# Scores on four row strips, decay products over 128 rows, slot-major second expert layer

### What is the reference?

```python
# attention: q = layernorm(x), k = v = ctx, per head
csum = cumsum(log_sigmoid(ftilde))
Dtilde = where(tril, csum[:, None] - csum[None, :], -inf) + itilde
D = exp(Dtilde - max_d)
Ctilde = (qh @ kh.T) * D / TAU
Htilde = Ctilde @ vh / (max(|Ctilde.sum(-1)|, exp(-max_d)) + 1e-6)
x = x + group_norm(Htilde)
# experts, xn = layernorm of layernormed x
dispatch, combine = softmax over tokens, softmax over slots, of logits
slot_in = einsum("bnd,bnes->besd", xn, dispatch)
h = gelu(einsum("besd,edh->besh", slot_in, w1) + b1)
slot_out = einsum("besh,ehd->besd", h, w2) + b2
out = x + einsum("besd,bnes->bnd", slot_out, combine)
```

### Which lines change?

Scores are taken straight from `QKT`, one product per head over that head's 32 rows, head r of a group of four on row strip r and into PSUM bank r; the copies into `QZ` are gone, and `args`, `scores` and `pv` now follow one another chunk by chunk. `GROW` and `MROW` have 128 rows, of which 4 carry data and 124 are zero, and `args` reads all 128. The second expert layer gives each batch's slots directly as rows, four experts' pairs on four column strips of 32; the copies and `soT` are gone.

```diff
-        QZ = sb("QZ", [P, 2, HPC, NC, DC, P])
-        MROW = sb("MROW", [RB + 4, H, SEQ], F32R)
-        GROW = sb("GROW", [RB + 4, H, SEQ], F32R)
+        MROW = sb("MROW", [P, 2, H, SEQ], F32R)
+        GROW = sb("GROW", [P, 2, H, SEQ], F32R)
...
# GpSimd, ahead of the batches and at batches 0, 1, 3 of its first loop
-            pool.memset(MROW[:].bitcast(F32), 1.0).then_inc(rows_one, 1)
+            pool.memset(GROW[:, 0].bitcast(F32), 0.0).then_inc(rows_zero, 1)
+            pool.wait_ge(rows_zero, 1)
+            pool.memset(GROW[0:4, 0].bitcast(F32), 1.0).then_inc(rows_one, 1)
...
-                    pool.memset(QZ[:, 0], 0.0).then_inc(qz_zero, 1)
...
                 if b == 1:
-                    pool.memset(QZ[:, 1], 0.0).then_inc(qz_zero, 1)
+                    pool.memset(MROW[:, 1].bitcast(F32), 0.0).then_inc(rows_zero, 1)
                 if b == 3:
-                    pool.memset(GROW[:].bitcast(F32), 1.0).then_inc(rows_one, 1)
+                    pool.memset(GROW[:, 1].bitcast(F32), 0.0).then_inc(rows_zero, 1)
+                    pool.wait_ge(rows_zero, 3)
+                    pool.wait_ge(mrow_zero, 1)
+                    pool.memset(MROW[0:4].bitcast(F32), 1.0).then_inc(rows_one, 2)
+                    pool.memset(GROW[0:4, 1].bitcast(F32), 1.0).then_inc(rows_one, 1)
...
# TensorE, args
-                        mm = pe.matmul(PS[:, 4 + k % 2, j * P:(j + 1) * P], GROW[RB * (b % 2):RB * (b % 2) + 4, h, c * P:(c + 1) * P],
-                                       MROW[RB * (b % 2):RB * (b % 2) + 4, h, c * P:(c + 1) * P], start=False, stop=(j == 3))
+                        mm = pe.matmul(PS[:, 4 + k % 2, j * P:(j + 1) * P], GROW[:, b % 2, h, c * P:(c + 1) * P],
+                                       MROW[:, b % 2, h, c * P:(c + 1) * P], start=False, stop=(j == 3))
...
-            def scores(b, c, hh):
...
-                pe.matmul(PS[:, 2 * c + hh, :], QKT[:, NC * b + c, DC + hh, :],
-                          QZ[:, b % 2, :, c, hh, :], start=True, stop=True).then_inc(s_ps, 1)
+            def scores(b, c):
+
+                t = NC * b + c
+                if t == 0:
+                    pe.wait_ge(qk_sb, NT)
+                    pe.wait_ge(row_step, 9)
+                else:
+                    pe.wait_ge(c_sb, t)
+                for hh in range(DC):
+                    for r in range(HPC):
+                        rows = slice(HD * r, HD * r + HD)
+                        mm = pe.matmul(PS[:, r, hh * P:(hh + 1) * P], QKT[rows, t, DC + hh, :],
+                                       QKT[rows, t, hh, :], start=True, stop=True)
+                mm.then_inc(s_ps, 1)
...
             for b in range(NB):
-                more = b + 1 < NB
                 for c in range(NC):
-                    for half in range(2):
...
+                    nb, n = divmod(NC * b + c + 1, NC)
+                    if nb < NB:
+                        args(nb, 2 * n, 2 * n + 2)
+                        scores(nb, n)
+                    pv(b, c, 0)
+                    if b == 2 and c == 1:
+                        rows_transposes(1)
+                    pv(b, c, 1)
                     if c == 0:
-                        if not more:
-                            p_xnT(0)
                         apply(b)
-                if more:
+                if b + 1 < NB:
                     state(b + 1)
+            p_xnT(0)
...
-            def soT(b):
...
+            def slot_out(b):
+                if b == 0:
+                    pe.wait_ge(ed_sb, NB)
                 if b >= 2:
                     pe.wait_ge(so_sb, b - 1)
                 for k in range(EC):
-                    for c in range(DC):
-                        tr = pe.transpose(PS[:, 2 + b % 2, k * D + c * P:k * D + (c + 1) * P],
-                                          SOT[:, c, b, k * EPC:(k + 1) * EPC, :].rearrange("p e s -> p (e s)"), ident[:])
-                tr.then_inc(soT_ps, 1)
+                    for j in range(4):
+                        p = 4 * k + j
+                        if b == 0 and j == 0:
+                            pe.wait_ge(hid_sb, 2 * k + 2)
+                        mm = pe.matmul(PS[32 * j:32 * j + 32, 2 + b % 2, k * D:(k + 1) * D], HSZ[:, b, p, :], W2[:, p, :],
+                                       start=True, stop=True)
+                mm.then_inc(so_ps, 1)
...
-            soT(0)
+            slot_out(0)
             for b in range(NB):
                 if b + 1 < NB:
-                    soT(b + 1)
+                    slot_out(b + 1)
                 comb(b)
...
# VectorE
             dve.memset(WZ[:], 0.0).then_inc(wz_zero, 1)
+            dve.memset(MROW[:, 0].bitcast(F32), 0.0).then_inc(mrow_zero, 1)
...
             def cmul(b, c):
-                dve.wait_ge(s_ps, DC * (NC * b + c + 1))
+                dve.wait_ge(s_ps, NC * b + c + 1)
                 dve.wait_ge(dec_sb, 4 * b + 2 * c + 2)
-                d = DEC[b % 2][:, c].rearrange("p h i -> p (h i)")
-                dve.tensor_tensor(d, PS[:, 2 * c:2 * c + 2, :].rearrange("p k n -> p (k n)"),
-                                  d, ALU.mult).then_inc(c_sb, 1)
+                d = DEC[b % 2][:, c].rearrange("p (r k) i -> p r (k i)", r=HPC)
+                dve.tensor_tensor(d, PS[:, 0:HPC, 0:DC * P], d, ALU.mult).then_inc(c_sb, 1)
```

More of the change, by code:

```diff
@@ L46, in xattn_ffn @@
     EPC = P // S
-    RB = 32
     assert NC == 2 and DC == 2 and EC == 2 and H == 8 and HID == 64 and NB * S == P
@@ L77, in xattn_ffn @@
         ED = flat[:, 14 * W:16 * W].rearrange("p (u c e) -> p u c e", u=2, c=NC)
-        SOT = flat[:, 0:8 * W].rearrange("p (k b e s) -> p k b e s", k=DC, b=NB, e=E)
         SO = flat[:, 8 * W:10 * W].rearrange("p (u k d) -> p u k d", u=2, k=EC)
@@ L81, in xattn_ffn @@
         HPB = flat[:, 12 * W:14 * W].rearrange("p (e n) -> p e n", e=EP)
-        QZ = sb("QZ", [P, 2, HPC, NC, DC, P])
-        HSZ = QZ[:, 0].rearrange("p r c k i -> p (r c k i)").rearrange("p (e q n) -> p e q n", e=EP, q=2)
-        XNQ = QZ[:, 1].rearrange("p r c k i -> p (r c k i)").rearrange("p (u c d) -> p u c d", u=4, c=NC)
-        B2R = XNQ[:, 2]
-        MROW = sb("MROW", [RB + 4, H, SEQ], F32R)
-        GROW = sb("GROW", [RB + 4, H, SEQ], F32R)
+        MROW = sb("MROW", [P, 2, H, SEQ], F32R)
+        GROW = sb("GROW", [P, 2, H, SEQ], F32R)
+        XNQ = X[:, 0:2 * NC].rearrange("p (u c) d -> p u c d", u=2)
+        HSZ = X[:, 2 * NC:6 * NC].rearrange("p t d -> p (t d)").rearrange("p (b e m) -> p b e m", b=NB, e=EP)
+        B2R = X[:, 6 * NC:6 * NC + EC]
         MHL = sb("MHL", [GH, 2, 2, SEQ], F32R)
@@ L154, in xattn_ffn @@
         rows_in = [sem("rows_in0"), sem("rows_in1")]
-        qz_in = [sem("qz_in0"), sem("qz_in1")]
         y_out = [sem("y_out0"), sem("y_out1")]
@@ L177, in xattn_ffn @@
         v_mean = sem("v_mean")
+        rows_zero = sem("rows_zero")
+        mrow_zero = sem("mrow_zero")
         rows_one = sem("rows_one")
-        qz_zero = sem("qz_zero")
         wz_zero = sem("wz_zero")
@@ L241, in xattn_ffn @@
         so_ps = sem("so_ps")
-        soa_sb = sem("soa_sb")
-        sov_sb = sem("sov_sb")
-        soT_ps = sem("soT_ps")
         so_sb = sem("so_sb")
@@ L280, in _ @@
                     sp.dma_start(BG[g * GH + H * b:g * GH + H * b + H, 0:1], v.unsqueeze(1)).then_inc(bias_in, 16)
[L282 to L290, removed]
             sp.dma_start(GNW[:], bc(gn_w)).then_inc(vec_in, 16)
@@ L299, in _ @@
                 sp.dma_start(W2[q * HID:(q + 1) * HID], w2.rearrange("(p q) h d -> q h p d", q=2)[q]).then_inc(moe_in, 16)
-            sp.wait_ge(rows_one, 2)
+            sp.wait_ge(rows_one, 4)
             for b in range(NB):
@@ L307, in _ @@
                     sp.wait_ge(arg_ps, 4 * (b - 1))
-                r0 = RB * (b % 2)
                 for a in range(2):
[L310 to L315, removed]
+                    sp.dma_start(MROW[2 + a:3 + a, b % 2].bitcast(F32), MHL[hb, b // GB, a, :].bitcast(F32)).then_inc(rows_in[b % 2], 16)
+                    sp.dma_start(GROW[a:a + 1, b % 2].bitcast(F32), GHL[hb, b // GB, a, :].bitcast(F32)).then_inc(rows_in[b % 2], 16)
+            sp.wait_ge(x1_sb, NB - 1)
             for k in range(EC):
@@ L435, in _ @@
                     residual(b + 1)
+            pool.wait_ge(x1_sb, 6)
             pool.memset(HSZ, 0.0).then_inc(hs_zero, 1)
@@ L486, in decay @@
                         act.wait_ge(hd_ps, 2 * (b - 2) + 2)
-                    act.activation(DEC[b % 2][:, c, 4 * half:4 * half + 4, :],
+                    act.activation(DEC[b % 2][:, c, half:H:2, :],
                                    PS[:, 4 + k % 2, :].rearrange("p (h i) -> p h i", h=4),
@@ L592, in _ @@
                     rows = slice(q * HID, q * HID + HID)
-                    act.activation(HSZ[rows, 4 * h:4 * h + 4, q, :], HPB[rows, 4 * h:4 * h + 4, :],
+                    act.activation(HSZ[rows, :, 4 * h:4 * h + 4, q * S:q * S + S].rearrange("p b e s -> p e b s"),
```

(44 more changed lines are left out.)

### Where does the old version spend its time?

How to read it: one execution, slowest core, us unless ns; L and a number is a source line. 1 busy time by engine, 2 the same in 40 slices (tenths; PEclk the granted TensorE clock), 3 DMA queues, 4 the chain that set the end, 5 groups by cost and what they waited for, 6 DMA issues and landing times.

```text
span 232.8 us, 3458 instructions
## 1 busy us (share of the span) xinstructions
PE 204.4 (88%) x1139; PEld 154.4 (66%) x1139; DVE 162.8 (70%) x393; ACT 92.9 (40%) x227; POOL 89.0 (38%) x118
## 2 busy tenths in 40 slices
PE   0479996698999999999999999886989997896993
PEld 0356663454777777767777778665879885785882
DVE  2699898613235495999998998999996582225673
ACT  2244395621134323223242424597578662621000
POOL 7689873301004327090656564747351000000000
PEclk9999999558999999999999999999799999999999
DMA  4994898000102020202020000100000000000334
GB/s 143 289 338 97 86 195 174 10 0 22 32 0 52 0 54 1 51 1 52 1 48 3 3 0 24 25 0 1 0 3 0 0 0 3 0 0 4 116 109 135
DMA packets 16609, 12.07 MB, mean 52 GB/s; under 512 B 6072, under 2 KB 16576, under 8 KB 16592
## 3 DMA queue, kind: packets, MB, share of 16 engines
q1 hardware_dynamic: 16592, 11.86, 20.4%
HBM read 7.39 MB, written 2.10 MB: 41 GB/s over the span
## 4 chain that ended last, share of the span: by engine, by line
PE 56%; DVE 25%; POOL 6%; issue 4%; DMA 3%; SPq 3%; ACT 2%; DVEq 0%; POOLq 0%
PE PS L683 11%; PE PS L717 10%; PE PS L669 8%; PE PS L874 6%; PE PS L786 4%; PE PS L665 4%; PE PS L851 3%; PE PS L742 2%; DMA X<-in_x 2%; DVE Q L920 2%; POOL VE L331 2%; DVE VM L906 1%; PE PS L864 1%; DVE NRM L1057 1%; DVE VM L903 1%
## 5 line engine op out<-in xcount | busy, mean ns | idle before, releaser
L683 PE MATMUL PS<-QZ,QKT 128*128 128x512 f32 x64 | 36.9, 669 | 0.0
L669 PEld LDWEIGHTS PS<-MROW,GROW 4*128 4x128 f32 x128 | 18.2, 201 | 13.0 <-issue 13.0
L665 PE MATMUL PS<-late,identr 128*128 128x512 f32 x32 | 21.1, 658 | 4.0 <-DMA GROW<-GHL 4.0
L403 POOL TENSOR_TENSOR SM<-SM,neghalf 128x16 f32<-128x16 f32 x8 | 23.9, 2992 | 0.7
L669 PE MATMUL PS<-MROW,GROW 4*128 4x128 f32 x128 | 22.8, 301 | 0.0
L487 ACT ACTIVATE C<-PS 128x512 f32<-128x512 f32 x16 | 9.5, 596 | 33.1 <-PE PS L669 33.1
L487 ACT ACTIVATE D<-PS 128x512 f32<-128x512 f32 x16 | 9.6, 597 | 24.5 <-PE PS L669 24.5
L401 POOL TENSOR_SCALAR SM<-SM 128x16 f32<-128x16 f32 x8 | 2.3, 288 | 44.3 <-DVE SM L1047 44.3
L717 PE MATMUL PS<-VE,D 128*128 128x33 f32 x128 | 17.2, 279 | 0.8 <-DVE D L1006 0.8
L717 PE MATMUL PS<-VE,C 128*128 128x33 f32 x128 | 16.8, 278 | 0.2 <-DVE C L1006 0.2
L717 PEld LDWEIGHTS PS<-VE,D 128*128 128x128 f32 x128 | 15.5, 191 | 2.0 <-DVE D L1006 1.0
(11 more groups left out here) (157 smaller groups left out, 456.5 us busy)
## 6 DMA issues: line engine op xcount, KB each, us to landing
X<-in_x SPq DMA_DIRECT2D x8, 256.0 KB, 5.3
C<-in_ctx SPq DMA_DIRECT2D x16, 128.0 KB, 4.4
QZ<-QKT SPq DMA_DIRECT2D x32, 64.0 KB, 2.0
W<-in_L_ffn_w SPq DMA_DIRECT2D x4, 512.0 KB, 8.4
out<-QKT SPq DMA_DIRECT2D x8, 256.0 KB, 2.1
MU<-in_L_ffn_mu SPq DMA_DIRECT2D x1, 256.0 KB, 4.2
MROW<-MHL SPq DMA_DIRECT2D x16, 8.0 KB
GROW<-GHL SPq DMA_DIRECT2D x16, 8.0 KB
```

The costliest lines, as they stand in the source:

```text
L403: pool.tensor_tensor(SM[:, u, 8], SM[:, u, 7], neghalf[:], ALU.pow).then_inc(gn_rs, 1)
L665: pe.matmul(PS[:, 4 + k % 2, :].rearrange("p (j i) -> p j i", j=4), identr[:], late[:].unsqueeze(1).to_broadcast([P, 4, P]), start=True, s ...
L669: mm = pe.matmul(PS[:, 4 + k % 2, j * P:(j + 1) * P], GROW[RB * (b % 2):RB * (b % 2) + 4, h, c * P:(c + 1) * P], MROW[RB * (b % 2):RB * (b ...
L683: pe.matmul(PS[:, 2 * c + hh, :], QKT[:, NC * b + c, DC + hh, :], QZ[:, b % 2, :, c, hh, :], start=True, stop=True).then_inc(s_ps, 1)
```

### What were the times without the change?

| what | value |
|---|---|
| time, median of 3 runs | 234.95 us (234.28 to 237.01) |
| the profiled execution, its own time | 234.55 us |
| its span in the trace, instructions | 232.8 us, 3458 |
| TensorE busy (share of the span) | 204.4 us (88%) |
| VectorE busy | 162.8 us (70%) |
| ScalarE, GpSimd busy | 92.9 us (40%), 89.0 us (38%) |
| chain that ended last, by engine | PE 56%, DVE 25%, POOL 6% |
| 60 to 80 us, busy of 20 | PE 20.00, DVE 6.97 |
| 100 to 120 us, busy of 20 | PE 19.75, DVE 19.21 |
| 80 to 143 us, VectorE's idle time that `pv` (L717) ended | 7.3 us |
| granted TensorE clock, 41 to 51 us and 56 to 163 us | 0.50, 1.00 of full speed |

### Faster or slower?

The edit cost 9.2% of the run time.

The changed kernel took 262.41 us (median of 4 executions, 255.63 to 269.65) beside 234.81 us before. The ratio is 1.092, 95% interval 1.077 to 1.106; it goes by the shorter executions (255.63 and 258.00), and the profile is of a longer one (266.82 us, span 265.1, mean granted clock 0.736 beside their 0.778 and 0.764), so differences between the profiles come out larger than this ratio. So the change makes the kernel slower by about a tenth.

What follows compares the result with a forecast made beforehand. The prediction took TensorE to set the pace from 43 to 140 us. It summed 235 - 14 (attention) + 5 (GpSimd) + 1 (tail) = 227 us, range 219 to 237.

Steps and rivals of the forecast that it cites:

- about 1.1 us for each of 16 chunks: Attention on TensorE: estimated saving per chunk from strip scores and rank-4 products, not all of it reaching the end; counted as minus 14.
- the slow-clock start: Start of attention, at the slow clock: 4 us of the 14 us saving were counted here.
- Scores on strips: Attention scores on TensorE: if the four row strips overlap, about 1.0 us per chunk instead of 1.88.
- Rank-4 products over 128 rows: Attention on TensorE: products that no longer change the number of rows save perhaps 0.2 us more per chunk.
- VectorE as the cap on the later batches: Later attention batches: VectorE, already busy 19.21 of 20 us, waited 7.3 us; hardly more can be given back; 5 us counted.
- GpSimd, plus 5 us: GpSimd fills: seven of 1.8 us replace four; work before the first decay rows is on the chain, about plus 5 us.
- The tail, plus 1 us: Expert layers at the end: second layer and copies go, each batch pays loads and passes; within 2 us, say plus 1.
- The rival that was named: Attention: strip weight loads go one after another, scores near 1.9 us per chunk, 240 us; slower by over 1% had 0.19.

### Why was the prediction wrong?

**Main cause.** The kernel became slower because TensorE's granted clock fell from 1.00 to 0.50 (2.4 to 1.2 GHz) for nearly all of attention once the wide score products (512 columns) were gone. Between 56 and 176 us TensorE was busy 120.00 of 120 us at 0.50, and a chunk took 8.22 us instead of 5.99. The change with score products of 512 columns put back (heads not separated, no copies) took 229.84 us at a clock of 1.00 in most of attention. The change as it is, with the mask product, of 512 columns as well, issued four more times in each chunk, took 240.21 us though it does more work; in its profile, of the shortest execution (233.38), the mean clock was 0.94 from 56 to 136 us. The kernel before with its score products narrowed to 128 columns (three heads in four left out), and nothing else altered but the multiply that reads them, fell to 0.50 and took 272.08 us.

Two other causes do not fit. It is not that the clock was never granted: in the changed kernel it was 1.00 from 52 to 55 us and then fell while TensorE ran the first value products. TensorE had waited 0.95 us shortly before, but the kernel before waited 0.83 us just ahead of its own first value product and stayed at 1.00. Nor is it how busy the weight loads are: they filled 17.21 of 20 us at 0.50 in the narrowed kernel (100 to 120) and 17.34 of 20 at 1.00 with the mask product repeated (116 to 136).

**The step that failed** is the sum's silent premise: "about 1.1 us for each of 16 chunks" priced the chunk with the old rows of the value, mask and rank-4 products, all taken at full clock. They did not keep these durations. The value products alone went from 2.02 to 3.55 us in a chunk, more than the scores gave back. So the attention stretch from the first to the last value product became 34.5 us longer in the profile, where a gain was forecast. The forecast took the wide products as cost only; here the full clock went with them, and the two mask products of 512 columns that a chunk kept in the changed and in the narrowed kernel did not hold it. The prediction saw the low clock only as a feature of the start ("the slow-clock start"), though the trace of before showed what it costs: four rank-4 products took 1.04 us at 0.50, in the line below, and 0.59 at 1.00.

```profile
43.63 1.04 PE PS L669 x4
```

**Scores on strips, about 1.0 us for a chunk:** the mechanism was right and the size better than forecast. It was 1.17 us at half clock, and 0.66 at full clock in the run with the repeated mask product, beside 1.77 for two wide products in the run with those put back: 2.7 times. The value products behind the strips took 1.90 us at full clock, beside 1.70 behind the wide products, so a chunk kept 0.91 us of the 1.11; what costs these 0.2 us was not tried. The Trainium skill's page "TensorEngine Tiling (Array Packing)", section Theoretical Speedup, puts the most at four times for one dimension of 32 or less. These runs stay below that, at 2.7.

**Rank-4 products over 128 rows, 0.2 us saved for a chunk:** right in direction, and a little more. With the mask products, at full clock, a chunk took 2 x (0.23 + 0.59) = 1.64 us before and 0.23 + 0.40 + 0.28 + 0.40 = 1.31 us in the run with wide scores. With these products over 4 rows again the changed kernel took 279.5 us, at half clock too.

**VectorE as the cap on the later batches:** it never came to act. VectorE was busy 16.23 of 20 us between 100 and 120, where it had been 19.21, since TensorE was now the limit all through. In the run with the wide scores put back, at full clock, the chain of waits leaves TensorE from 85.1 to 98.3 us for VectorE and GpSimd, and TensorE waited 2.6 us there; from 116 to 136 both were full, VectorE with 19.45 of 20 us and TensorE with 20.00, and the chain stayed on TensorE. So a cap shows there in part.

**GpSimd, plus 5 us:** right as far as the chain shows; no run took the fills away. The fills at the fourth batch lie on the chain (3.5 and 1.9 us), and the first mask product came at 47.26 us instead of 42.84, 4.4 later.

**The slow-clock start, minus 4 us:** a gain, and a larger one. The first value product came 3.4 us earlier in spite of the fills: from the first mask product to it took 7.3 us, after 15.1. Both kernels do the scores and the decay of the whole first batch ahead of it. The scores took 1.17 + 0.73 us in place of 5.87, the mask and rank-4 products 3.7 in place of 7.1; the mean granted clock of this stretch was 0.77, after 0.62 before.

**The tail, plus 1 us:** mis-sized by 5 us, the good way. From the first bias add of the expert layers to the end it took 28.4 us after 32.4. From that add to the first combining product it was 12.1 us and is 3.6. Each batch then pays 2.92 us (1.00 for the column strips, 1.92 for combining) where it paid 0.44 + 1.73 = 2.17. So what the tail gains ahead of its first combining product was booked too low.

**The rival that was named** (weight loads one after another, scores near 1.9 us, 240 us) did not happen: the scores took 0.66 us at full clock. The time ended on its side by another way that the prediction did not name. The Trainium skill states, in "TensorE: Matmul & The Clock Gate", section Part 1: The HAM clock gate, that "the default state is throttled, and activity releases the throttle". The runs agree in direction: the mean clock was 0.736 in the profile of the changed kernel, and 0.948 in that of the run with more mask products. They also show that an engine whose records fill 20.00 of 20 us can still be at 0.50, so the busy share of a profile is not a forecast of the clock.

**What stays open:** the executions of the changed kernel spread from 255.63 to 269.65 us, and of the one with the repeated mask product from 233.38 to 241.56. Their mean clocks differ with the times (0.778 at 255.63, 0.736 at 266.82), but why one execution has more of the full clock than another was not tried. Nor was any number of 512-column products tried between that of the changed kernel and that of the run with four more in a chunk.

### What carries over to other kernels?

Before wide matmuls are cut to narrow ones on a TensorE-bound stretch, ask whether the granted clock will stay, and price the whole stretch at both levels: here a saving of 1.2 us in a chunk's scores at full clock was outweighed by everything else in the chunk running slower. Read the clock row beside the busy row, as 20.00 of 20 us busy at 0.50 looks like a saturated engine and is half of one. Where packed products are wanted, try them with wide ones still in; here more of them (the repeated mask product) brought the kernel back near its old time (233.38 to 241.56 us beside 234.81), not clearly below it. Try the parts of a change one by one, as the 128-row decay products and the column-strip expert layer paid while the scores' strips did not.

### What did the runs show of the hardware?

- Redundant products paid for themselves: four extra 512-column mask products in each chunk, 0.93 us at full clock, went with a kernel 22 us shorter than the changed one (240.21 against 262.41 us, medians).
- Four products read over 4 rows took 1.04 us, and 0.75 us over 128 rows with 124 of them zero, both at a granted clock of 0.50.
- 16 instructions on four row strips (32 rows, 128 columns) took 0.66 us at full clock and 1.17 at half.
- A GpSimd fill of 2048 elements took 1.8 to 1.9 us on 4, 36 and 128 partitions alike.
